# Routed results scattered with an add onto a residual table in device memory, instead of plainly and added at the end

## The edit

A second table in device memory, `sums`, holds the residual: each group's rows of X are written to it during the mixers, five groups behind the loads of the experts' weights. GpSimd's scatter gets `compute_op=ALU.add` and adds each result row onto its token's row of `sums`. Two scatters that can meet in a row are kept apart: for every tile from the fourth on, GpSimd loads a semaphore value from the plan (`tile_wait`) that makes it wait for the tile before where the expert changes, and before each spare tile. Padding rows go to 256 rows behind the tokens' instead of out of bounds. Results have two buffers instead of three. At the end `sums` is copied to the output by eight DMAs.

```diff
@@ mixers, SyncE @@
+            def residual_out(g):
+                sp.wait_ge(x_rwkv, g + 1)
+                sp.dma_start(sums[g * GT:(g + 1) * GT, :].rearrange("(t p) c -> p t c", p=P), tiles(g)).then_inc(sums_in, 16)
             for g in range(GROUPS):
                 experts(g)
+                if g >= BEHIND:
+                    residual_out(g - BEHIND)
+            for g in range(GROUPS - BEHIND, GROUPS):
+                residual_out(g)
...
+            sp.dma_start(sums[TOKENS:TOKENS + E_SLOTS, :].rearrange("(n p) c -> p n c", p=P), empty[:, :, 0:C]).then_inc(sums_in, 16)
...
+            sp.wait_ge(sums_in, 16 * (GROUPS + 1))
@@ mixers, VectorE, end of the plan @@
+            link(nc.vector.tensor_tensor(new[:, 1:NT], cnt[:, 1:NT], cnt[:, 0:NT - 1], ALU.not_equal))
+            link(nc.vector.tensor_scalar(spare[:, :], cnt[:, :], float(ER), None, ALU.is_equal))
+            link(nc.vector.tensor_tensor(new[:, 1:NT], new[:, 1:NT], spare[:, 1:NT], ALU.max))
+            dve.wait_ge(due_set, 1)
+            link(nc.vector.tensor_copy(due[:, :], duei[:, 0:NT]))
+            link(nc.vector.scalar_tensor_tensor(out=tile_wait[:, 1:NT], in0=new[:, 1:NT], scalar=16.0 * SUB, in1=due[:, 0:NT - 1],
+                                                op0=ALU.mult, op1=ALU.add))
@@ routed_experts @@
-    OUTS = 3
-    LOAD = 8
-    YBUFS = 4
+    OUTS = 2
+    PARTS_OUT = 8
@@ routed_experts, SyncE @@
             for j in range(NT):
                 load(j)
             for i in range(OUTS):
-                sp.wait_ge(scattered[i], SUB * 16 * ((NT - 1 - i) // OUTS + 1))
-            for n in range(YBUFS):
-                load_results(n)
-            for n in range(TILES // LOAD):
-                store(n)
-                if n + YBUFS < TILES // LOAD:
-                    load_results(n + YBUFS)
-            sp.wait_ge(x_out, 16 * (TILES // LOAD))
+                sp.wait_ge(summed[i], SUB * 16 * ((NT - 1 - i) // OUTS + 1))
+            rows_ = TOKENS // PARTS_OUT
+            flat = out.rearrange("b s c -> (b s) c")
+            for n in range(PARTS_OUT):
+                sp.dma_start(flat[n * rows_:(n + 1) * rows_, :], sums[n * rows_:(n + 1) * rows_, :]).then_inc(x_out, 16)
+            sp.wait_ge(x_out, 16 * PARTS_OUT)
@@ routed_experts, GpSimd @@
             for j in range(NT):
+                if j > OUTS:
+                    base = SUB * 16 * ((j - 1) // OUTS)
+                    last = pool.value_load(tile_wait[0:1, j:j + 1], min_val=base, max_val=base + SUB * 16)
                 pool.wait_ge(tgt, j + 1)
                 pool.wait_ge(y_out, j + 1)
+                if j > OUTS:
+                    wait_apart(pool, idx_ok, summed[(j - 1) % OUTS], last)
+                elif j > 0:
+                    pool.wait_ge(summed[j - 1], SUB * 16)
                 for n in range(SUB):
-                    nc.gpsimd.indirect_dma_start(out=results, out_offset=bass.IndirectOffsetOnAxis(
+                    nc.gpsimd.indirect_dma_start(out=sums, out_offset=bass.IndirectOffsetOnAxis(
                         ap=IT[:, j % OUTS, n:n + 1], axis=0), in_=YS[:, j % OUTS, n, :], in_offset=None,
-                        bounds_check=2 * TOKENS - 1, oob_is_err=False).then_inc(scattered[j % OUTS], 16)
+                        bounds_check=TOKENS + E_SLOTS - 1, oob_is_err=True, compute_op=ALU.add).then_inc(summed[j % OUTS], 16)
@@ routed_experts, VectorE @@
                 if j >= OUTS:
-                    dve.wait_ge(scattered[j % OUTS], SUB * 16 * (j // OUTS))
+                    dve.wait_ge(summed[j % OUTS], SUB * 16 * (j // OUTS))
...
-            for n in range(TILES // LOAD):
-                xn = X[:, n * LOAD:(n + 1) * LOAD, :].rearrange("p t c -> p (t c)")
-                dve.wait_ge(loaded[(NT + n) % TURN], landed(NT + n))
-                nc.vector.tensor_tensor(xn, xn, Y[:, n % YBUFS, 0, :], ALU.add).then_inc(mixed, 1)
-                dve.wait_ge(mixed, n + 1)
-                nc.vector.tensor_tensor(xn, xn, Y[:, n % YBUFS, 1, :], ALU.add).then_inc(added, 1)
```

More of the change, by code:

```diff
@@ L732, in _, with mixers @@
                         pvt(g, 0)
-def mixers(nc, chip, X, ident, sorted_rows, tile_expert, tile_row, tables, routed, t):
+def mixers(nc, chip, X, ident, sorted_rows, sums, tile_expert, tile_row, tile_wait, tables, routed, t):
     W1T, W2T, B1 = routed.W1T, routed.W2T, routed.B1
@@ L805, in mixers @@
         one, ioti, iot = sb("one", [1, ER]), sb("ioti", [1, NT], I32), sb("iot", [1, NT])
-        after, moved = sb("after", [1, NT, ER - 1]), sb("moved", [1, NT, ER - 1])
-        cnt, shift, at_row = sb("cnt", [1, NT]), sb("shift", [1, NT]), sb("at_row", [1, NT])
+        after = sb("after", [1, NT, ER])
+        cnt, shift, at_row, new, spare, due = (sb(n, [1, NT]) for n in ("cnt", "shift", "at_row", "new", "spare", "due"))
+        duei = sb("duei", [1, NT + NT % 2], I32)
         PT0, PT1, PO, PM = (chip.ps(ctx, n, [P, GT]) for n in ("bpt0", "bpt1", "bpo", "bpm"))
@@ L831, in mixers @@
             sem(n) for n in "l_full l_out a_full a_out a_scaled f_full f_out bias_full bias_out".split())
-        plan_made, pad_set, pads_in = (sem(n) for n in "plan_made pad_set pads_in".split())
+        plan_made, pad_set, pads_in, sums_in, due_set = (sem(n) for n in "plan_made pad_set pads_in sums_in due_set".split())
         N_IN = 16 * len(tables.loads)
+        BEHIND = 5
         STEPS = GROUPS + LAST
@@ L908, in _ @@
             nc.gpsimd.iota(starti[:, :], pattern=[[CAP, ER]], base=0, channel_multiplier=0).then_inc(consts, 1)
-            nc.gpsimd.iota(goal[:, :, :], pattern=[[TOKENS, TOP], [1, TILES]], base=0,
-                           channel_multiplier=TILES).then_inc(consts, 1)
+            nc.gpsimd.iota(goal[:, :, :], pattern=[[0, TOP], [P, TILES]], base=0, channel_multiplier=1).then_inc(consts, 1)
+            nc.gpsimd.iota(duei[:, :], pattern=[[16 * SUB, (NT + 1) // 2], [0, 2]], base=0, channel_multiplier=0).then_inc(due_set, 1)
             nc.gpsimd.memset(tri[:, :], 1.0).then_inc(consts, 1)
@@ L922, in _ @@
             pool.wait_ge(pad_set, 1)
-            nc.gpsimd.memset(empty[:, :, C:ROW].bitcast(I32), 4 * TOKENS).then_inc(pad_set, 1)
+            nc.gpsimd.iota(empty[:, :, C:C + 1].bitcast(I32), pattern=[[P, SUB], [0, 1]], base=TOKENS, channel_multiplier=1)\
+                .then_inc(pad_set, 1)
             def add_bias(g):
@@ L1321, in _ @@
             link(nc.vector.tensor_tensor_scan(ends[:, :], one[:, :], pad[:, :], 0.0, ALU.mult, ALU.add))
-            link(nc.vector.tensor_tensor(after[:, :, :], iot[:, :].unsqueeze(2).to_broadcast([1, NT, ER - 1]),
-                                         ends[:, 0:ER - 1].unsqueeze(1).to_broadcast([1, NT, ER - 1]), ALU.is_ge))
+            link(nc.vector.tensor_tensor(after[:, :, :], iot[:, :].unsqueeze(2).to_broadcast([1, NT, ER]),
+                                         ends[:, :].unsqueeze(1).to_broadcast([1, NT, ER]), ALU.is_ge))
             link(nc.vector.tensor_reduce(cnt[:, :], after[:, :, :], AX.X, ALU.add))
-            link(nc.vector.tensor_copy(tile_expert[:, :], cnt[:, :]))
+            link(nc.vector.tensor_scalar(tile_expert[:, :], cnt[:, :], float(ER - 1), None, ALU.min))
             link(nc.vector.tensor_scalar(gain[:, :], pad[:, :], -1.0, float(CAP), ALU.mult, ALU.add))
-            link(nc.vector.tensor_tensor(moved[:, :, :], after[:, :, :],
+            link(nc.vector.tensor_tensor(after[:, :, 0:ER - 1], after[:, :, 0:ER - 1],
                                          gain[:, 0:ER - 1].unsqueeze(1).to_broadcast([1, NT, ER - 1]), ALU.mult))
-            link(nc.vector.tensor_reduce(shift[:, :], moved[:, :, :], AX.X, ALU.add))
+            link(nc.vector.tensor_reduce(shift[:, :], after[:, :, 0:ER - 1], AX.X, ALU.add))
             link(nc.vector.tensor_tensor(at_row[:, :], iot[:, :], shift[:, :], ALU.add))
@@ L1497, in _, with routed_experts @@
                         fold(e)
-def routed_experts(nc, chip, idx_ok, X, ident, sorted_rows, tile_expert, tile_row, routed, out, NT):
+def routed_experts(nc, chip, idx_ok, ident, sorted_rows, sums, tile_expert, tile_row, tile_wait, routed, out, NT):
     WX, W2T, H, HT = routed.WX, routed.W2T, routed.H, routed.HT
@@ L1518, in routed_experts @@
         YS = sb("YS", [P, OUTS, SUB, C])
-        Y = sb("Y", [P, YBUFS, TOP, LOAD * C])
-        results = chip.dram("results", [2 * TOKENS, C], F32)
         PT = [chip.ps(ctx, f"xpt{n}", [P, E_SLOTS]) for n in range(2)]
@@ L1526, in sem @@
             return chip.sem(ctx, "x_" + name)
-        loaded, scattered = ([sem(f"{n}{i}") for i in range(turns)] for n, turns in (("loaded", TURN), ("scattered", OUTS)))
-        (t_full, t_out, h_full, h_out, y_full, y_biased, y_out, tgt, mixed, added, x_out) = (
-            sem(n) for n in "t_full t_out h_full h_out y_full y_biased y_out tgt mixed added x_out".split())
+        loaded, summed = ([sem(f"{n}{i}") for i in range(turns)] for n, turns in (("loaded", TURN), ("summed", OUTS)))
```

(9 more changed lines are left out.)

## The computation

```python
xf = x.reshape(-1, D)                       # 8192 tokens, D = 128
logits = _ln(xf, router_ln_scale, router_ln_bias) @ router_w.T + router_b
topw, topi = jax.lax.top_k(softmax(logits), 2)
topw = topw / jnp.sum(topw, axis=-1, keepdims=True)
gates = jnp.zeros((T, E)).at[jnp.arange(T)[:, None], topi].set(topw)
def expert(ls, lb, W1, B1, W2, B2):         # W1 is 512 x 128
    h = gelu(_ln(xf, ls, lb) @ W1.T + B1)
    return h @ W2.T + B2
ys = jax.vmap(expert)(...)                  # 8 experts
x = x + jnp.einsum('te,etd->td', gates, ys)
```

## The kernel as it stood

| | before |
|---|---|
| median of 3 runs | 1179.33 us (1176.21 to 1179.85) |
| profiled execution: its time, its span | 1175.48 us, 1173.4 us |
| PE, DVE, ACT, POOL busy | 912.6, 726.6, 645.7, 543.8 us |
| L1581 scatter of results on POOL | 142 x 983 ns, 139.5 us |
| moe_Y<-results | 16 issues of 512 KB, 8.0 us to landing |
| out<-X | 8 issues of 512 KB, 8.2 us to landing |

### Profiler output for the unedited kernel

The page is one execution under the profiler, slowest core; times in us unless marked ns, Lnnn a source line. Parts: engine busy times, 40 slices in busy tenths (PEclk is TensorE's granted clock), DMA queues, the critical chain, the costliest instruction groups (busy, mean ns, idle before and its releaser), DMA issues. The chain is left out here.

```text
span 1173.4 us, 24458 instructions
## 1 busy us (share of the span) xinstructions
PE 912.6 (78%) x7775; PEld 648.9 (55%) x7775; DVE 726.6 (62%) x2108; ACT 645.7 (55%) x1397; POOL 543.8 (46%) x839
## 2 busy tenths in 40 slices
PE   2289999999999999358877677754159999999950
PEld 0124454444545444257666565543049999999950
DVE  4088999888999895135578888875313333333326
ACT  1038888888888888235476767642024444444420
POOL 7766566566556400001036555555515555555540
PEclk9979999999999999867798999986569999999985
DMA  6322222222222210271012222111144444444439
GB/s 172 93 56 58 58 58 59 79 76 73 58 58 58 67 48 3 56 219 65 31 61 71 80 80 75 60 37 37 50 133 157 156 164 161 158 159 156 157 105 368
DMA packets 95034, 113.56 MB, mean 97 GB/s; under 512 B 13956, under 2 KB 72410, under 8 KB 94848
## 3 DMA queue, kind: packets, MB, share of 16 engines
q1 hardware_dynamic: 86272, 95.08, 26.7%
q0 software_dynamic: 8640, 16.93, 4.4%
HBM read 31.73 MB, written 23.09 MB: 47 GB/s over the span
## 5 line engine op out<-in xcount | busy, mean ns | idle before, releaser
L524 DVE TENSOR_REDUCE attn_NM<-attn_smax 128x2 f32<-128x512 f32 x512 | 325.1, 683 | 58.8 <-PE attn_smax L613 56.6
L461 ACT ACTIVATE attn_PR<-attn_score 128x512 f32<-128x512 f32 x512 | 278.1, 599 | 59.6 <-PE attn_score L629 57.1
L1633 ACT ACTIVATE moe_HG<-moe_xph,moe_We 128x256 f32<-128x256 f32 x284 | 121.4, 473 | 179.2 <-PE moe_xph L1655 179.2
L1581 POOL DMA_INDIRECT results<-moe_YS,moe_IT x142 | 139.5, 983 | 151.3 <-DVE moe_IT L1599 127.2
L629 PE MATMUL attn_score<-attn_QP,attn_KP 64*128 64x256 bf16 x1024 | 165.3, 273 | 12.0 <-DVE attn_NM L524 9.1
L613 PE MATMUL attn_smax<-attn_KP,attn_QP 64*128 64x256 bf16 x1024 | 170.2, 279 | 3.4 <-DVE attn_NM L524 3.3
L942 POOL DMA_INDIRECT sorted_rows<-mix_ZX,mix_SI x128 | 126.6, 989 | 67.5 <-issue 67.5
L1665 PEld LDWEIGHTS moe_xpy<-attn_W2T,moe_HG 128*128 128x128 f32 x1136 | 137.8, 192 | 3.6
L661 PE MATMUL attn_pv<-attn_PR,attn_V 128*32 128x256 f32 x2048 | 136.8, 385 | 3.3 <-ACT attn_PVS L469 2.6
L1665 PE MATMUL moe_xpy<-attn_W2T,moe_HG 128*128 x1136 | 138.1, 275 | 0.0
L1606 DVE TENSOR_TENSOR moe_YB<-moe_xpy,moe_We 128x256 f32<-128x256 f32 x71 | 30.1, 424 | 172.6 <-PE moe_xpy L1665 172.6
(11 more groups left out here) (255 smaller groups left out, 1459.6 us busy)
## 6 DMA issues: line engine op xcount, KB each, us to landing
moe_We<-attn_WX SPq DMA_DIRECT2D x71, 322.0 KB, 2.6
attn_QP<-attn_S SPq DMA_DIRECT2D x96, 128.0 KB
attn_KP<-attn_S SPq DMA_DIRECT2D x96, 128.0 KB
moe_GX<-sorted_rows SPq DMA_DIRECT2D x71, 130.0 KB, 2.1
mix_W<-attn_L SPq DMA_DIRECT2D x32, 257.0 KB, 2.4
moe_Y<-results SPq DMA_DIRECT2D x16, 512.0 KB, 8.0
attn_w_raw<-in_L_ffn_w SPq DMA_DIRECT2D x16, 256.0 KB, 6.6
out<-X SPq DMA_DIRECT2D x8, 512.0 KB, 8.2
```

What stands on the lines that cost most here:

```text
L461: nc.scalar.activation(PR[:, n % PRB, :], SC[n % SCB][:, :], ACT.Exp).then_inc(exp_out, 1)
L524: nc.vector.tensor_reduce(NM[:, k % NMB, :, h ^ 1], PM[n % SCB][:, :].rearrange("p (t m) -> p t m", t=TPB), AX.X, ALU.max, negate=True).th ...
L1581: nc.gpsimd.indirect_dma_start(out=results, out_offset=bass.IndirectOffsetOnAxis(ap=IT[:, j % OUTS, n:n + 1], axis=0), in_=YS[:, j % OUTS, ...
L1633: nc.scalar.activation(HG[:, j % 2, n, :], PH[n][:, :], ACT.Gelu, bias=We[:, j % TURN, H + n:H + n + 1])\
```

## Forecast, written ahead of the run

Routed stage bound by TensorE (3.73 us a tile) until the last scatter, then by transfers; about 21 us gained at the end minus 6 us for waits, spare tiles and plan: 15 us less, 1164 us, 8 in 10 between 1152 and 1200.

## Timing with the edit

The edit cost 1.6% of the run time.

The changed kernel takes 1196.18 us (median of 4 runs, 1194.15 to 1200.27) against 1178.09 us for the kernel before beside it: a ratio of 1.0158 with a 95% interval of 1.0124 to 1.0193. The forecast was 1164 us and faster, with a range of 1152 to 1200 us: the time lies inside the range, but the kernel moved the other way. The profiled spans are 1193.2 and 1173.4 us, 19.8 us apart.

The account below looks back on a forecast made before the run.

Parts of the forecast that it names:

- The tail: Kernel's end after the last scatter lands: reads of results and adds go, a copy stays; 14.5 us against 35.3, gain about 21.
- The residual's writes and the longer plan: Before the routed stage: the residual's 4.2 MB go out during the mixers, off the path; five more plan steps within 6 us.
- The waits, the two buffers and the spare tiles: Routed stage: some three chained spare tiles at least 4.4 us instead of 3.73, seven expert changes, five plan steps: 6 us.
- The strongest way to the other side: GpSimd in routed stage: adding scatter 0.3 us longer each, 4.6 us a tile, 60 us lost, 1224 us; slower given 0.28.
- The two buffers: Routed stage, two result buffers instead of three: second scatter lands about 2.3 us later, 2.1 us spare for read and add.

## Looking back

### Why the prediction was wrong

**The main cause.** The kernel became slower because GpSimd has to wait for the previous tile's scatters to land where the expert changes (and for the second and third tile), and because the adding scatter takes GpSimd so long that a tile held by such a wait is never made up. Nine held tiles started 5.9 to 6.7 us after the one before instead of 3.73, 22.5 us more together, and the shortest distance behind them was 3.71 us, two adding scatters with their gaps, against TensorE's 3.73. With the plain scatter put back alone (nothing is added then; waits and two buffers kept), the kernel took 1158.25 us against 1175.8 before, and the tiles' mean distance (from one tile's first scatter to the next one's) was 3.731 us; with the adding scatter kept and these waits taken away (each choice adds into its own half of a longer table, and the second half is left out of the output) it took 1177.26 us. So both are needed, the long scatter and the waits: without the long scatter nothing of the 28.4 us lost over the real tiles is left, and without the waits only 7.4 us, which a third buffer brought down to 0.9.

Putting the plain scatter back changes two things, its time on GpSimd and its landing. The nine held distances sum to 44.0 us with it instead of 56.1, so 12.1 of the 22.5 us go because the holds are shorter; the other 10.4 us are still lost at the holds and made up behind them. What a short instruction with the late landing would leave was not tried.

**The tail: right.** The prediction put the end, from the landing of the last scatter, at 14.5 us instead of 35.3, 21 us less. It measured 16.2 instead of 35.3, 19.1 us less. The copy within device memory moved 262 GB/s as a mean over its 16 us, where the prediction had taken the 347 GB/s of the old end's loads and stores and 2.5 us for start and landing.

**The residual's writes and the longer plan: right, nothing lost that shows.** The first scatter starts at 875.52 us instead of 874.90; over the profiled runs of this document that start lies between 870.95 and 879.88, so the 0.6 us are not resolved.

**The waits, the two buffers and the spare tiles: the step that failed.** The prediction put all of them and the plan at 6 us together; the trace has 38.9 (0.6 for the start, 22.5 for the nine holds, 5.9 for the other real tiles, 8.1 for three spare ones, 1.8 for the last landing). Its own prices come to a little more than 6, 0.67 us each for seven changes of expert and three spare tiles, and the two waits at the start were not counted. But what it mis-sized is the hold. It priced the adding scatter in its main sum as a plain one: 0.98 us on GpSimd and a landing 2.3 us later, less even than the plain one's median of 2.7. The adding one measured 1.55 us and 3.6 us. So a held tile came 5.9 to 6.7 us after the one before, and a spare one 5.9 to 6.0, instead of the 4.4 forecast; with the plain scatter back the spare ones did come at 4.4 to 4.5. And it charged every hold once, without asking whether it could be made up. Of the 1.47 us that GpSimd was idle in each tile the adding scatter left 0.02, so every hold was paid in full. With the plain scatter one tile was held for 6.08 us, but the next two followed at 2.57 and 3.42 us.

That 1196 us lies inside the stated 1152 to 1200 us is due to the width of the range: the sum gave 1164 us, the way to the other side 1224 us, and neither has the holds as they came.

**The strongest way to the other side: the right suspect, the wrong account.** The prediction named a longer adding scatter, 0.3 us more each, as the way to a slower kernel, and let it set the pace at 4.6 us a tile and the time at 1224 us. The instruction became longer by 0.57 us, nearly twice that, but by itself it cost almost nothing: without the waits and with three buffers the tiles' mean distance was 3.744 us and the kernel took 1165.23 us. The account had added the register load (0.58) and the delay from result to scatter (0.83) to the two instructions. On the trace neither adds to the pace once GpSimd is never idle: back to back, tiles follow at 3.71 us, two times 1.55 and 0.30. An engine's saturated pace is read from its back-to-back stretches, not summed from latencies.

**The two buffers: a small part.** The prediction found 2.1 us spare for the read and add in memory, counted from a landing after 2.3 us. The median landing of 3.6 us and the second scatter's start 0.57 us later take 1.9 of them, and single landings took up to 5.0 us. So the spare time is used up in part of the tiles: the distances without a hold average 3.83 us. With three buffers, the waits kept, the kernel took 1191.43 us and these distances were 3.730 us.

The Trainium skill, page "DMA: Bandwidth & Descriptors", section "Rules for kernel authors", says that an accumulating DMA reads its destination and writes it later with nothing holding the bytes in between, so that another write landing there is lost, and that one has to wait for the earlier DMA's semaphore. By that rule the waits cannot be dropped while both choices add onto one table. The later landing, 3.6 us instead of 2.7, fits with a read ahead of the write; a lost write is shown by no run here.

### What to carry to other kernels

A wait in a pipeline is priced by how long it holds and by how much slack the waiting engine has to catch up afterwards; a change that adds waits and fills the same engine's slack, as here (1.47 us idle a tile became 0.02), pays for every one of them in full. Do not price an adding indirect DMA by the plain one's row: here it was 1.58 times as long on GpSimd and landed 0.9 us later. And keep apart what a DMA saves at the end of a kernel from what it does to the pipeline that feeds it: here 19 us saved in the tail were less than the 39 lost ahead of it.

### What the hardware showed that was not expected

The adding scatter of 128 rows of 512 bytes takes GpSimd 1552 ns (median) against 982 for the plain one, in every run with one or the other, whatever the table or the number of buffers. The profile page of the changed kernel counts many more packets on GpSimd's queue than that of the run with the plain scatter (packets, MB, share of 16 engines):

```profile
q0 software_dynamic: 24544, 17.84, 10.5%
```

With the plain scatter in the same kernel:

```profile
q0 software_dynamic: 8640, 17.84, 4.7%
```

The bytes are the same, but there are 24544 - 8640 = 15904 packets more, 112 for each of the 142 scatters. Before, 270 scatters (142 and the 128 of the mixers) share 8640 packets, 32 each; an adding one makes 144, which would be one for each of its 128 rows and 16 more. Whether these packets or the work of making them set the 1.55 us was not tried.

The register load that GpSimd does for every tile from the fourth on cost nothing that can be seen: in back-to-back stretches the two scatters of a tile and the first of the next follow at the same 1.85 to 1.86 us.
